# Diagonals of 73 to 92 cells: h and its sums to TensorE whole in fp32, without halves of h

## The diff under test

On steps whose next diagonal has 73 to 92 cells, h is only made in fp32. It is not rounded or split; one fp32 sum of the neighbours is made, and TensorE multiplies h and the sum in fp32 by an unsplit copy of the weights, five matmuls for fifteen. The rows of h get one element of padding in front, so that the left neighbour of the first cell can be read from them.

```diff
+        "w_full": sb("gate_w_full", [P, NG, P]),
...
                 chain(dve.tensor_copy(hi, w[:]))
+                chain(dve.tensor_copy(keep["w_full"][:].rearrange("p g m -> p (g m)"), w[:, NG * P:2 * NG * P]))
                 chain(dve.tensor_tensor(lo, w[:], hi, ALU.subtract))
...
@@ -762,6 +764,7 @@
 AHEAD = 3
 MERGED = 10
 DIRECT = 72
+WHOLE = 92
 GRID = 1.5 * 2.0 ** 13
 BIAS_ROWS = 65
 
@@ -804,9 +807,12 @@
             return ctx.enter_context(nc.semaphore(name))
 
         w_split, w_bias, bias, ps_scale = prepared["w_split"], prepared["w_bias"], prepared["bias"], prepared["ps_scale"]
+        w_full = prepared["w_full"]
         ones = sb("ones", [P, 2 * HW], BF16)
         xhat = [sb(f"xhat{s}", [P, ROWS, B, HW]) for s in range(X2_SLOTS)]
-        h_rows = [sb(f"h_rows{s}", [P, B, ROWS, HW]) for s in range(H_SLOTS)]
+        h_padded = [sb(f"h_rows{s}", [P, 1 + B * ROWS * HW]) for s in range(H_SLOTS)]
+        h_rows = [t[:, 1:].rearrange("p (b r i) -> p b r i", b=B, r=ROWS) for t in h_padded]
+        h_total = sb("h_total", [P, B, HW])
         x_split = sb("x_split", [P, SPLIT_SLOTS, 2, B, HW], F16)
         h_split = [sb(f"h_split{s}", [P, 2, B, HW + 2], F16) for s in range(2)]
         hsum = sb("hsum", [P, 2, B, HW], F16)
@@ -867,12 +873,26 @@
             d = steps[k][0] + 1
             return d < DIAGS and not MERGED < diagonal(d)[1] <= DIRECT
 
+        def whole(k):
+
+            return summed(k) and DIRECT < diagonal(steps[k][0] + 1)[1] <= WHOLE
+
         def rounded_product(k):
 
             return steps[k][0] + 1 < DIAGS and not summed(k)
 
+        def neighbours(k):
+
+            d, b0, b1 = steps[k]
+            j0, m = diagonal(d + 1)
+            t = h_padded[d // ROWS % H_SLOTS]
+            return [t[:, q:q + B * ROWS * HW].rearrange("p (b r i) -> p b r i", b=B, r=ROWS)[:, b0:b1, d % ROWS, j0:j0 + m]
+                    for q in range(2)]
+
         def h_at(k):
 
+            if whole(k):
+                return H_STEP * (k + 1)
             return H_STEP * k + (2 if rounded_product(k) else 1)
 
         def high_at(k):
...
@@ -991,6 +1011,19 @@
                     product(g, 0, 0, x_lo)
                     product(g, 0, 1, x_hi)
 
+
+                if before[k] is not None and whole(before[k]):
+                    pe.wait_ge(h_done, H_STEP * (before[k] + 1))
+                    for g, cells in zip(("f0", "f1"), neighbours(before[k])):
+                        pe.matmul(gate_ps[g], w_full[:, GATES.index(g), :], cells,
+                                  start=False, stop=True, skip_group_check=True)
+                    pe.wait_ge(sums_done, sums_through(before[k]))
+                    for g in ("i", "o", "c"):
+                        done = pe.matmul(gate_ps[g], w_full[:, GATES.index(g), :], h_total[:, b0:b1, i0:i0 + n],
+                                         start=False, stop=True, skip_group_check=True)
+                        if g != "i":
+                            done.then_inc(gates_done, 1)
+                    continue
 
                 prev = h_split[(d + 1) % 2]
                 if before[k] is not None:
@@ -1120,8 +1153,8 @@
                         dve.wait_ge(h_cleared, blk + 1)
                     if blk >= HW // ROWS:
                         dve.wait_ge(h_cleared, H_SLOTS + blk - HW // ROWS + 1)
-                dve.tensor_tensor(h_here(k), o, t, ALU.mult).then_inc(h_done, 1)
-                if d + 1 < DIAGS and not rounded_product(k):
+                dve.tensor_tensor(h_here(k), o, t, ALU.mult).then_inc(h_done, H_STEP if whole(k) else 1)
+                if d + 1 < DIAGS and not rounded_product(k) and not whole(k):
                     dve.wait_ge(h_done, h_at(k))
                     dve.tensor_scalar(h_split[d % 2][:, 0, b0:b1, here], h_here(k), GRID, GRID,
                                       ALU.add, ALU.subtract).then_inc(h_done, 1)
@@ -1130,7 +1163,7 @@
                 d, b0, b1 = steps[k]
                 i0, n = diagonal(d)
                 here = slice(1 + i0, 1 + i0 + n)
-                if d + 1 < DIAGS:
+                if d + 1 < DIAGS and not whole(k):
                     dve.wait_ge(h_done, H_STEP * k + H_BOTH)
                     dve.tensor_tensor(h_split[d % 2][:, 1, b0:b1, here], h_here(k),
                                       h_split[d % 2][:, 0, b0:b1, here], ALU.subtract).then_inc(h_done, 1)
@@ -1138,7 +1171,12 @@
             def h_sums(k):
 
                 d, b0, b1 = steps[k]
-                if summed(k):
+                if whole(k):
+                    j0, m = diagonal(d + 1)
+                    up, left = neighbours(k)
+                    dve.wait_ge(h_done, H_STEP * (k + 1))
+                    dve.tensor_tensor(h_total[:, b0:b1, j0:j0 + m], up, left, ALU.add).then_inc(sums_done, 1)
+                elif summed(k):
                     j0, m = diagonal(d + 1)
                     split = h_split[d % 2]
                     dve.wait_ge(h_done, H_STEP * k + H_LO)
@@ -1160,7 +1198,7 @@
                 h_and_its_high(k)
                 h_low(k)
 
-                if alternate(k):
+                if alternate(k) and not whole(k):
                     kept_parts(k + 1)
                     h_sums(k)
                 else:
```

More of the change, by code:

```diff
@@ L961, in _ @@
             for s in range(H_SLOTS):
-                pool.memset(h_rows[s][:], 0.0).then_inc(h_cleared, 1)
+                pool.memset(h_padded[s][:], 0.0).then_inc(h_cleared, 1)
             for blk in range(len(blocks)):
```

## The computation

```python
def col_step(carry, cols):
    h_l, c_l = carry
    pf0, pf1, pi, po, pc, h_u, c_u = cols
    f0 = jax.nn.sigmoid(pf0 + h_u @ uf0)
    f1 = jax.nn.sigmoid(pf1 + h_l @ uf1)
    hsum = h_u + h_l
    it = jax.nn.sigmoid(pi + hsum @ ui)
    ot = jax.nn.sigmoid(po + hsum @ uo)
    cp = jnp.tanh(pc + hsum @ uc)
    c = f0 * c_u + f1 * c_l + it * cp
    h = ot * jnp.tanh(c)
    return ((h, c), (h, c))
# pf0 .. pc are x @ wf0 .. x @ wc plus biases; output: x + h
```

## Baseline

| what | value |
|---|---|
| median of 3 runs | 2066.18 us (2064.02 to 2067.3) |
| profiled execution, its own time | 2064.94 us |
| its span | 2063.2 us |
| TensorE (PE) busy | 1821.5 us, 88% |
| VectorE (DVE) busy | 1723.0 us, 84% |
| ScalarE (ACT) busy | 1238.2 us, 60% |
| granted clock, mean | 0.947 |
| granted clock, every stretch from 900 to 1950 us | 1.00 |
| chain that ended last, by engine | DVE 40%, PE 10%, ACT 7% |

### Profiler output for the unedited kernel

The page is one execution under the profiler, slowest core; times in us unless marked ns, Lnnn a source line. Parts: engine busy times, 40 slices in busy tenths (PEclk is TensorE's granted clock), DMA queues, the critical chain, the costliest instruction groups (busy, mean ns, idle before and its releaser), DMA issues.

```text
span 2063.2 us, 50332 instructions
## 1 busy us (share of the span) xinstructions
PE 1821.5 (88%) x20445; PEld 1374.2 (67%) x20445; DVE 1723.0 (84%) x5063; ACT 1238.2 (60%) x2441; POOL 295.1 (14%) x386
## 2 busy tenths in 40 slices
PE   6999999996766864799999999999999998999874
PEld 2444444442322324789998889988899888999873
DVE  4899988985766975788889999999999999888874
ACT  2776767666322324677766666666666666667662
POOL 3343434332111111000000000000000000000000
PEclk9999999998888985899999999999999999999985
DMA  7667676652999989665633333333322333335445
GB/s 307 268 268 270 266 275 261 264 216 82 321 387 397 382 307 230 114 117 94 116 73 76 78 81 83 82 80 77 75 61 59 69 76 73 61 69 96 76 79 106
DMA packets 214617, 333.74 MB, mean 162 GB/s; under 512 B 133744, under 2 KB 170992, under 8 KB 208240
## 3 DMA queue, kind: packets, MB, share of 16 engines
q1 hardware_dynamic: 195760, 238.51, 34.8%
q0 software_dynamic: 16896, 66.85, 17.8%
q10 hardware_dynamic: 1728, 25.17, 2.9%
HBM read 187.69 MB, written 133.96 MB: 156 GB/s over the span
## 4 chain that ended last, share of the span: by engine, by line
DVE 40%; PE 10%; ACT 7%; issue 3%; SPq 1%; POOL 1%; DMA 0%; DVEq 0%; ACTq 0%
PE gates_ps L978 9%; DVE kept L1086 7%; ACT tanh_c L1063 6%; DVE cell L1104 6%; DVE h_split L1135 6%; DVE h_rows L1123 5%; DVE kept_sum L1091 4%; DVE new L1097 4%; DVE h_split L1126 3%; DVE hsum L1145 3%; DVE h_split L1114 2%; SPq L923 1%; PE gates_ps L985 1%; ACT gates L1052 1%; POOL h_rows L945 0%
## 5 line engine op out<-in xcount | busy, mean ns | idle before, releaser
L978 PE MATMUL gates_ps<-x_split,gate_w_split 128*128 128x26 f16 (+48 forms) x7350 | 525.5, 222 | 8.6 <-issue 4.8
L978 PE MATMUL gates_ps<-h_split,gate_w_split 128*128 128x28 f16 (+46 forms) x7422 | 446.3, 210 | 57.8 <-DVE h_split L1126 25.5
L978 PEld LDWEIGHTS gates_ps<-x_split,gate_w_split 128*128 128x128 f16 x7350 | 458.6, 98 | 12.5 <-issue 3.8
L239 PE MATMUL conv_ps<-x_in,toep 128*128 128x512 f32 x1024 | 458.1, 601 | 9.3 <-POOL x_in L218 8.9
L978 PEld LDWEIGHTS gates_ps<-h_split,gate_w_split 128*128 128x128 f16 x7422 | 374.8, 98 | 80.9 <-DVE h_split L1114 30.8
L1063 ACT ACTIVATE tanh_c<-cell 128x36 f32<-128x36 f32 (+31 forms) x490 | 155.0, 316 | 391.6 <-DVE cell L1104 390.2
L1052 ACT ACTIVATE gates<-gates_ps,ps_scale 128x144 f32<-128x144 f32 (+31 forms) x490 | 339.9, 694 | 53.0 <-PE gates_ps L978 47.8
L239 PEld LDWEIGHTS conv_ps<-x_in,toep 128*128 128x128 f32 x1024 | 189.6, 190 | 231.2 <-issue 218.5
L978 PE MATMUL gates_ps<-hsum,gate_w_split 128*128 128x154 f16 (+60 forms) x2169 | 219.4, 245 | 28.4 <-DVE hsum L1145 23.1
L1086 DVE TENSOR_TENSOR kept<-gates,cell 128x72 f32<-128x72 f32 (+31 forms) x490 | 211.5, 432 | 33.5 <-ACT gates L1052 31.0
L275 ACT ACTIVATE gate<-conv_ps 64x1024 f32<-64x1024 f32 x128 | 130.4, 1019 | 167.1 <-PE conv_ps L239 166.0
(11 more groups left out here) (112 smaller groups left out, 1953.8 us busy)
## 6 DMA issues: line engine op xcount, KB each, us to landing
x_in<-x_tiles SPq DMA_DIRECT2D x32, 2312.0 KB, 8.7
out<-h_rows POOLq DMA_DIRECT2D x31, 2048.0 KB, 14.0
conv_scratch<-soft SPq DMA_DIRECT2D x32, 1024.0 KB, 5.1
h_in<-conv_scratch SPq DMA_DIRECT2D x64, 512.0 KB, 5.4
xr_in<-x_res SPq DMA_DIRECT2D x64, 512.0 KB, 6.4
toep<-toeplitz SPq DMA_DIRECT2D x32, 512.0 KB, 9.7
out<-skewed ACTq DMA_DIRECT2D x8, 2048.0 KB, 17.3
out<-skewed_last ACTq DMA_DIRECT2D x4, 2048.0 KB, 17.3
```

What stands on the lines that cost most here:

```text
L239: mm = pe.matmul(conv_ps[m % CONV_RING][:, bb * TILES:(bb + 2) * TILES], toep[g % SLOTS][:, c, right, :], rhs, start=(right == 0), stop=(r ...
L978: return pe.matmul(gate_ps[g], w_split[:, w_half, part, GATES.index(g), :], rhs, start=start, stop=stop, skip_group_check=True)
```

## Forecast, written ahead of the run

VectorE was taken to set the pace before the change and TensorE after it; 80 steps gaining a mean of 0.1 us make 8 us, giving 2058 us, range 2047 to 2070 us.

## Timing with the edit

New time over old: 0.9969, so close to no change.

| kernel | median | runs |
|---|---|---|
| before | 2066.09 us (2062.96 to 2070.1) | 20 |
| changed | 2060.12 us (2057.24 to 2062.27) | 20 |

The ratio is 0.9969 [0.9963, 0.9975]: the kernel is faster by 0.31%, about 6 us.

A forecast was written before the change was run, and what follows sets the result against it.

The forecast's parts named there:

- VectorE set the pace before: Where the change acts, a step takes VectorE 2.92 us at 170 columns; TensorE waits 0.21 us for the halved sums.
- VectorE alone could step in about 2.3 us: VectorE's chain loses rounding (0.25 us) and low half (0.34 us): 2.92 - 0.6 = 2.3 us a step.
- TensorE would be the limit after, at 2.88 us with 170 columns: TensorE's step at 170 columns: 19 x 73 + 10 x 149 = 2.88 us, against 2.48 us before, nearly without gaps.
- five fp32 products cost ten passes of double length: TensorE's five fp32 products of h are two instructions each, 149 ns at 170 columns; an fp16 product takes 73 ns.
- The rival, that each fp32 product is paced by its weight load of 190 ns: Ten loads pace TensorE: 3.29 us a step at 170 columns, some 30 us added, about 2096 us; chance of slower 0.18.
- the gain at the small sizes: Step at 154 columns: 1.26 + 1.34 = 2.60 us against 2.79, a gain of about 0.19 us, more below.
- the two flanks: 20 sizes, two flanks and two halves make 80 steps at a mean gain of 0.1 us, that is 8 us.
- the crossing lies between 170 and 184 columns: A step gains 0.04 us at 170 columns and loses a few hundredths at 184.

## Looking back

### Why the prediction was right, and where a size was off

**The main cause.** On these 80 steps VectorE set the pace, and the change takes its rounding and its low half, about 0.6 us, out of every step; TensorE's fp32 products then take most of it back by becoming the limit themselves. With the halves left out and the products kept in fp16 the kernel took 2030.87 us, 34 us less than before (ratio 0.9833); with fp32 products, as the change has them, it took 2060.12 us (0.9969). With the halves made again but read by nobody it took 2072.01 us (1.0029). So the net gain of 6 us is 34 us won on VectorE less 28 us spent on TensorE.

**That VectorE set the pace before: right.** Before, the chain around 1128 us held VectorE's and ScalarE's work and none of TensorE's, and TensorE waited 0.21 us a step for the sums.

**That VectorE alone could step in about 2.3 us: too low, without consequence.** With the halves left out and the products kept in fp16, a step of 170 columns took 2.52 us, and from 1060 to 1160 us VectorE waited in that kernel for ScalarE's tanh alone. As TensorE needs 2.89 us with the fp32 products, the forecast of the time did not hang on the 2.3.

**That TensorE would be the limit after, at 2.88 us with 170 columns: right.** The changed kernel takes 2.89 us there, from one block of sum products to the next, without a gap. The busy time alone could not have said so. The windows from 1060 to 1160 us, first the changed kernel's, then that with the unused halves:

```profile
1060.00:1160.00 100.00, 100.00 (x1040) 98.48 (x1038) 79.35 (x252) 69.75 (x154) 3.48 (x3) 1.00 0.51 99
```

```profile
1060.00:1160.00 100.00, 99.92 (x995) 94.08 (x993) 88.20 (x307) 62.57 (x145) 3.61 (x3) 1.00 0.45 86
```

TensorE's matmuls are busy 99.92 us of 100 in the second, where VectorE's chain sets the step. What differs is the time of the weight loads, 94.08 us against 98.48, and the chain. The Trainium skill, Perfetto Trace Analysis, "Identifying the Most-Contended Engine", says that matmul busy time is a poor measure of how close TensorE is to its peak and names the busy share of weight loads as a better one; the two windows agree.

**That five fp32 products cost ten passes of double length: right.** An fp32 product is recorded as two instructions, and the ten of a step of 170 columns take 1.48 us, 148 ns each, where an fp16 product takes 74. The forecast, from the long matmuls of the convolution, was 149. Five fp32 products are thus worth about twenty fp16 ones, five more than the fifteen they replace. The Trainium skill, FP8 and Floating Point Precision, "TensorE Precision Notes", says that true fp32 takes four passes through the array; the two instructions of two fp16 lengths each agree.

**The rival, that each fp32 product is paced by its weight load of 190 ns: wrong.** The loads last 188 to 190 ns, but instructions follow one another every 148 ns at 170 columns, so the loads overlap. No loss of 30 us came of it.

**The term that was mis-sized: the gain at the small sizes.** The forecast scaled 73 ns for an fp16 product and 149 ns for an fp32 instruction in proportion from 170 columns to 154, got 1.26 + 1.34 = 2.60 us for the step, and a gain of 0.19 us there. Measured at 77 cells on the way up it is 2.655 us against 2.795 before, a gain of 0.14 us. A step of 154 columns in the changed kernel:

```profile
1076.79 0.43 PE L1005 MATMUL gates_ps<-ones,gate_w_bias 65*128 65x154 bf16 x4
1077.06 1.18 PE L998 MATMUL gates_ps<-x_split,gate_w_split 128*128 128x154 f16 x15
1078.07 0.73 PE L1018 MATMUL gates_ps<-h_rows,gate_w_full 128*128 128x154 f32 x4
1078.64 0.95 PE L1022 MATMUL gates_ps<-h_total,gate_w_full 128*128 128x154 f32 x6
1079.43 0.43 PE L1005 MATMUL gates_ps<-ones,gate_w_bias 65*128 65x154 bf16 x4
```

From start to start the 19 products of bias and x take 1.28 us and the ten fp32 instructions 1.36 us, each term 0.02 us more than forecast. At 180 columns on the way up the change loses 0.03 us, as was said of 184. So the two flanks gave 7.1 us instead of 8, and not all of it by the forecast's sum: the steps from 74 to 91 cells on the way up and from 92 to 74 on the way down, 74 of them, gave 6.1 us, 0.083 us each. The other 1.0 us came at the ends of the two stretches, where the two kinds of step meet. The forecast had no term for these ends, nor for the 2.4 us given back elsewhere in these executions; that 2060.12 us lies within about 2 us of 2058 is in part luck.

**That the crossing lies between 170 and 184 columns: right.** A step of the changed kernel is 0.02 us shorter than before at 86 cells (172 columns), equal at 88 and 0.03 us longer at 90 on the way up, and equal at 90 on the way down. With fp32 on all diagonals up to 128 cells the kernel took 2098.61 us, and its step at 124 cells was 4.145 us against 3.700.

### What to carry to other kernels

Taking work off the engine that sets the pace is worth only the distance to what limits next; here about 0.6 us of VectorE's work was removed, the step became 0.43 us shorter while TensorE's products stayed in fp16 (2.53 us for 2.96 at 172 columns), and 0.02 us was left with the fp32 products that replaced them. So add up the second engine's step first, by product and by size. Where both grow with size at different rates, find the crossing: the fp32 products gained below about 88 cells and lost above.

### What the runs showed that was not expected

- On the 80 steps, in all kernels with the change, VectorE starts h 0.06 us later after ScalarE's tanh than before (0.23 us idle for 0.17). There its wait for tanh is an instruction of its own on its queue, recorded on 75 of the 80 steps, which the kernel before doesn't have. It costs nothing while TensorE is the limit, and about 5 us when VectorE is. What splits the wait off is open; raising a counter by 3 instead of 1 is the one difference in these instructions and was not tried by itself.
- This choice of order in VectorE's stream doesn't matter to the changed kernel: with the next step's kept parts ahead of the sum it took 2058.05 us, the ratio to before again 0.9969. The two products on h itself give TensorE 0.62 us of work, enough to cover the later sum.
